# The first adjacency chunk is read, cast and stored in the operand stage of a four-layer graph kernel

## What was changed

Pieces 0 to 35 are loaded, cast and stored in operands0, in a ring of three buffers, on the queue and on ScalarE; read_and_sum0 begins with its first steps and with loads from piece 36 on. In operands0 the copies of the transposed tiles go from ScalarE to VectorE, ScalarE's four exponentials stand behind the cast of piece 18, and the stores of operands0 stand at given places between the stores of the pieces. SyncE waits at the end of operands0 for all stores of the pieces.

```diff
--- before.py
+++ after.py
@@ -50,9 +50,10 @@
     NPR = T // 2
     NQ1 = NC * NPR
     IDLE = 2
-    HB = T // 2
-    GB = 8 if HB % 8 == 0 else 4
-    NG = HB // GB
+    PIECE = N // 4
+    NPC = CT * 4
+    FIRST = NPC + 4
+    ALL = NC * NPC
     U0W = 3 * HEADS * HW
     R0W = 6 * HEADS * HW + T
 
@@ -80,6 +81,11 @@
     cols = dram("cols", [P, 5, T], F32)
 
     maskn_rows = maskn.rearrange("t p n -> (t p) n")
+
+    adj_t = adj.rearrange("(t p) n -> t p n", p=P)
+
+    def part_of(a, q):
+        return a[q // 4, :, (q % 4) * PIECE:(q % 4 + 1) * PIECE]
 
     def tiles(a):
         return a.rearrange("(t p) c -> p t c", p=P)
@@ -190,8 +196,19 @@
         dch, z_ok, e_ok, negs_ok, negs_tr, negs_cp, rows_st, r_ok, r_st, e_st = (
             sem("o_" + n) for n in ("dch", "z_ok", "e_ok", "negs_ok", "negs_tr", "negs_cp", "rows_st",
                                     "r_ok", "r_st", "e_st"))
+        RING = 3
+        raw = sb("o_raw", [P, RING, PIECE], I32)
+        one = sb("o_one", [P, RING, PIECE], BF16)
+        neg = sb("o_neg", [P, RING, PIECE], BF16)
+        xT = sb("o_xT", [P, 2, P], F32)
+        pT = ps("o_pT", [P, 2, SUB], F32)
+        pH = ps("o_pH", [P, 2, SUB], F32)
+        pT_ready, xT_ready, pH_ready, h_ready, cast_ok = (
+            sem("o_" + n) for n in ("pT_ready", "xT_ready", "pH_ready", "h_ready", "cast_ok"))
+        raw_in = [sem(f"o_ri{r}") for r in range(RING)]
+        neg_st = [sem(f"o_ns{r}") for r in range(RING)]
+        one_st = [sem(f"o_os{r}") for r in range(RING)]
         blk = block()
-        tensor, scalar, vector = project(blk, sem, ps, sb, "o", lambda t: X[:, t], Wx, P + 2 * HEADS, h, (loaded, 16 * 5), (w_ok, 1))
         TH = min(P, HEADS * T)
         NTR = HEADS * T // TH
 
@@ -202,23 +219,50 @@
             sp.dma_start(Wn[:], W0).then_inc(loaded, 16)
             sp.dma_start(sd[:, 0:1], src0.rearrange("a h d -> (h d) a")).then_inc(loaded, 16)
             sp.dma_start(sd[:, 1:2], dst0.rearrange("a h d -> (h d) a")).then_inc(loaded, 16)
-            sp.wait_ge(which_ok, 2)
-            sp.dma_start(rhs0[:, :, R0W - T:], which[:]).then_inc(which_st, 16)
-            for n in range(T // QT):
+
+            def load(q):
+                if q >= RING:
+                    sp.wait_ge(cast_ok, (q - RING + 1) * 2)
+                sp.dma_start(raw[:, q % RING], part_of(adj_t, q)).then_inc(raw_in[q % RING], 16)
+
+            def store(q):
+                sp.wait_ge(cast_ok, q * 2 + 2)
+                sp.dma_start(part_of(maskn, q), one[:, q % RING]).then_inc(one_st[q % RING], 16)
+                sp.dma_start(part_of(negn, q), neg[:, q % RING]).then_inc(neg_st[q % RING], 16)
+
+            def store_rhs(n):
                 sp.wait_ge(r_ok, n + 1)
-                sp.dma_start(rhs0[:, n * QT:(n + 1) * QT, :R0W - T], r3[:].rearrange("p t k c -> p t (k c)")).then_inc(r_st, 16)
-            sp.wait_ge(dcol_ok, 1)
-            sp.wait_ge(e_ok, 4)
-            sp.dma_start(ab0, e[:, 0:2]).then_inc(e_st, 16)
-            sp.dma_start(d0_cols, dcol[:]).then_inc(e_st, 16)
-            sp.wait_ge(negs_cp, NTR)
-            rr = rows[0:HEADS].rearrange("h (t p) -> (h t) p", p=P)
-            for n in range(NTR):
-                sp.dma_start(rr[n * TH:(n + 1) * TH], negsT[:TH, n]).then_inc(rows_st, 16)
+                sp.dma_start(rhs0[:, n * QT:(n + 1) * QT, :R0W - T], r3[:].rearrange("p t k c -> p t (k c)")
+                             ).then_inc(r_st, 16)
+
+            for q in range(RING - 1):
+                load(q)
+            for q in range(FIRST):
+                if q + RING - 1 < FIRST:
+                    load(q + RING - 1)
+                store(q)
+                if q == 2:
+                    sp.wait_ge(which_ok, 2)
+                    sp.dma_start(rhs0[:, :, R0W - T:], which[:]).then_inc(which_st, 16)
+                if q in (22, 26, 30, 34):
+                    store_rhs((q - 22) // 4)
+                if q == 24:
+                    sp.wait_ge(dcol_ok, 1)
+                    sp.wait_ge(e_ok, 4)
+                    sp.dma_start(ab0, e[:, 0:2]).then_inc(e_st, 16)
+                    sp.dma_start(d0_cols, dcol[:]).then_inc(e_st, 16)
+                if q == 25:
+                    sp.wait_ge(negs_cp, NTR)
+                    rr = rows[0:HEADS].rearrange("h (t p) -> (h t) p", p=P)
+                    for n in range(NTR):
+                        sp.dma_start(rr[n * TH:(n + 1) * TH], negsT[:TH, n]).then_inc(rows_st, 16)
             sp.wait_ge(rows_st, 16 * NTR)
             sp.wait_ge(e_st, 32)
             sp.wait_ge(which_st, 16)
             sp.wait_ge(r_st, 16 * (T // QT))
+            for r in range(RING):
+                sp.wait_ge(one_st[r], FIRST // RING * 16)
+                sp.wait_ge(neg_st[r], FIRST // RING * 16)
 
         @blk.gpsimd
         def _(pool):
@@ -227,14 +271,22 @@
 
         @blk.scalar
         def _(act):
-            scalar(act)
-            act.wait_ge(z_ok, 1)
-            nc.scalar.activation(e[:, 0], z[:, :, 0], ACT.Exp).then_inc(e_ok, 1)
-            act.wait_ge(z_ok, 2)
-            nc.scalar.activation(e[:, 1], z[:, :, 1], ACT.Exp).then_inc(e_ok, 1)
-            act.wait_ge(z_ok, 3)
-            nc.scalar.activation(e[:, 2], z[:, :, 0], ACT.Exp).then_inc(e_ok, 1)
-            nc.scalar.activation(e[:, 3], z[:, :, 0], ACT.Exp, scale=SLOPE).then_inc(e_ok, 1)
+            for q in range(FIRST):
+                r = q % RING
+                act.wait_ge(raw_in[r], (q // RING + 1) * 16)
+                if q >= RING:
+                    act.wait_ge(one_st[r], q // RING * 16)
+                    act.wait_ge(neg_st[r], q // RING * 16)
+                nc.scalar.copy(one[:, r], raw[:, r]).then_inc(cast_ok, 1)
+                nc.scalar.activation(neg[:, r], raw[:, r], ACT.Copy, bias=NEG, scale=-NEG).then_inc(cast_ok, 1)
+                if q == 18:
+                    act.wait_ge(z_ok, 1)
+                    nc.scalar.activation(e[:, 0], z[:, :, 0], ACT.Exp).then_inc(e_ok, 1)
+                    act.wait_ge(z_ok, 2)
+                    nc.scalar.activation(e[:, 1], z[:, :, 1], ACT.Exp).then_inc(e_ok, 1)
+                    act.wait_ge(z_ok, 3)
+                    nc.scalar.activation(e[:, 2], z[:, :, 0], ACT.Exp).then_inc(e_ok, 1)
+                    nc.scalar.activation(e[:, 3], z[:, :, 0], ACT.Exp, scale=SLOPE).then_inc(e_ok, 1)
 
         @blk.vector
         def _(dve):
@@ -253,7 +305,16 @@
             dve.wait_ge(w_mm, 1)
             link(nc.vector.tensor_copy(Wx[:, :P], pW[:, 0, :P]))
             nc.vector.tensor_copy(Wx[:, P:], pW[:, 1, :2 * HEADS]).then_inc(w_ok, 1)
-            vector(dve)
+            for n in range(T + 1):
+                if n < T:
+                    dve.wait_ge(pT_ready, n + 1)
+                    if n >= 2:
+                        dve.wait_ge(pH_ready, n - 1)
+                    nc.vector.tensor_copy(xT[:, n % 2], pT[:, n % 2, :P]).then_inc(xT_ready, 1)
+                if n:
+                    dve.wait_ge(pH_ready, n)
+                    nc.vector.tensor_copy(h[:, n - 1], pH[:, (n - 1) % 2, :P + 2 * HEADS]).then_inc(h_ready, 1)
+            dve.wait_ge(h_ready, T)
             s, d = h[:, :, P:P + HEADS], h[:, :, P + HEADS:]
             nc.vector.tensor_reduce(top[:], d.rearrange("p t h -> p h t"), AX.X, ALU.max).then_inc(top_ok, 1)
 
@@ -297,7 +358,18 @@
             pe.wait_ge(heads_ok, 1)
             nc.tensor.transpose(pW[:, 0, :P], Wn[:], ident[:])
             nc.tensor.matmul(pW[:, 1, :2 * HEADS], Wn[:], heads[:], start=True, stop=True).then_inc(w_mm, 1)
-            tensor(pe)
+            pe.wait_ge(w_ok, 1)
+            nc.tensor.transpose(pT[:, 0, :P], X[:, 0], ident[:]).then_inc(pT_ready, 1)
+            for n in range(T):
+                if n + 1 < T:
+                    if n:
+                        pe.wait_ge(xT_ready, n)
+                    nc.tensor.transpose(pT[:, (n + 1) % 2, :P], X[:, n + 1], ident[:]).then_inc(pT_ready, 1)
+                pe.wait_ge(xT_ready, n + 1)
+                if n >= 2:
+                    pe.wait_ge(h_ready, n - 1)
+                nc.tensor.matmul(pH[:, n % 2, :P + 2 * HEADS], xT[:, n % 2], Wx[:], start=True,
+                                 stop=True).then_inc(pH_ready, 1)
             pe.wait_ge(negs_ok, 1)
             nf = negs[:].rearrange("p h t -> p (h t)")
             for n in range(NTR):
@@ -310,9 +382,6 @@
     def read_and_sum0(sb, ps, sem, block):
         W2 = 2 * HEADS * HW
         RW = 3 * W2
-        PIECE = N // 4
-        NPC = CT * 4
-        LEAD = 4
         RING = 4
         STEPS = 4
         NI = T // STEPS
@@ -342,26 +411,19 @@
         neg_st = [sem(f"s_ns{r}") for r in range(RING)]
         one_st = [sem(f"s_os{r}") for r in range(RING)]
         blk = block()
-        adj_t = adj.rearrange("(t p) n -> t p n", p=P)
-        FIRST = NPC + LEAD
-        ALL = NC * NPC
-
         def piece_at(ch, j):
             q = FIRST + ch * NPC + j // 2
```

(41 more changed lines are left out.)

## The program it belongs to

```python
# x: (8192, 128) f32, adj: (8192, 8192) int32
def _L0_gnn_ref(x, adj, W, attn_src, attn_dst):      # 4 heads of 32
    h = (x @ W.T).reshape(n, H, HEAD_DIM)
    e_src = jnp.sum(h * attn_src, axis=-1)
    e_dst = jnp.sum(h * attn_dst, axis=-1)
    e = e_src[:, None, :] + e_dst[None, :, :]
    e = jax.nn.leaky_relu(e, negative_slope=NEG_SLOPE)
    e = jnp.where((adj == 0)[:, :, None], -jnp.inf, e)
    alpha = jax.nn.softmax(e, axis=1)
    return jnp.einsum('ijh,jhd->ihd', alpha, h).reshape(n, -1)

x = _layernorm(x + _L0_gnn_ref(x, adj, L0_gnn_W, L0_gnn_attn_src, L0_gnn_attn_dst), axis=-1)
x = _layernorm(x + _L1_gnn_ref(x, adj), axis=-1)                    # max over the neighbours
x = _layernorm(x + _L2_gnn_ref(adj, x, L2_gnn_attn), axis=-1)       # attention, dense weights
x = _layernorm(x + _L3_gnn_ref(x, L3_gnn_W, L3_gnn_a, adj, 8192), axis=-1)  # attention with a threshold
```

## Where the time went without the edit

| what | before |
|---|---|
| median of 3 runs | 11598.14 us |
| the profiled execution's own time | 11599.77 us |
| its span | 11597.9 us |
| TensorE busy | 9612.6 us (83%) |
| VectorE busy | 9626.6 us (83%) |
| ScalarE busy | 5035.9 us (43%) |
| mean granted TensorE clock | 0.934 of full speed |
| int32 adjacency pieces loaded | 256 of 1024 KB |
| 0/1 mask pieces stored | 256 of 512 KB |
| negated mask pieces stored | 256 of 512 KB |

### One profiled run, no edit

How to read it: one execution, slowest core, us unless ns; L and a number is a source line. 1 busy time by engine, 2 the same in 40 slices (tenths; PEclk the granted TensorE clock), 3 DMA queues, 4 the chain that set the end, 5 groups by cost and what they waited for, 6 DMA issues and landing times. The chain is left out here.

```text
span 11597.9 us, 312144 instructions
## 1 busy us (share of the span) xinstructions
PE 9612.6 (83%) x112903; PEld 7135.9 (62%) x112904; DVE 9626.6 (83%) x10885; ACT 5035.9 (43%) x4193; POOL 3.2 (0%) x6
## 2 busy tenths in 40 slices
PE   1588888888919999999999999965999947888884
PEld 0588888888904444444444444435999936888884
DVE  3577777778868888888888888878999969999996
ACT  3555555554201111111111111105999937888883
POOL 0000000000000000000000000000000000000000
PEclk6899999999959999999999999987999978999997
DMA  6999999998431111111111111113333327777774
GB/s 213 320 288 285 284 290 285 290 283 238 114 130 31 31 31 33 31 31 32 30 32 31 32 31 33 31 60 117 100 100 100 100 76 166 152 153 152 153 153 117
DMA packets 1983778, 1496.03 MB, mean 129 GB/s; under 512 B 1675042, under 2 KB 1808674, under 8 KB 1948452
## 3 DMA queue, kind: packets, MB, share of 16 engines
q1 hardware_dynamic: 1956644, 1467.15, 49.5%
q10 hardware_dynamic: 26752, 23.54, 0.7%
HBM read 747.97 MB, written 338.69 MB: 94 GB/s over the span
## 5 line engine op out<-in xcount | busy, mean ns | idle before, releaser
L755 PE MATMUL p_rowv<-p_hot,p_parts 128*128 x16920 | 3910.1, 382 | 96.4 <-issue 15.4
L755 PEld LDWEIGHTS p_rowv<-p_hot,p_parts 128*128 x16920 | 1654.2, 98 | 2295.8 <-issue 690.7
L831 DVE TENSOR_TENSOR p_best<-p_rowv,p_best x2050 | 2507.2, 1223 | 427.2 <-PE p_rowv L755 374.2
L435 DVE SCALAR_TENSOR_TENSOR p_s_m<-p_s_negs,p_s_d,p_s_mask 128x1024 bf16<-128x1024 f32 x1536 | 1881.1, 1280 | 746.1 <-DMA p_s_mask<-maskn 639.6
L809 ACT CAST p_order<-p_count 128x512 bf16<-128x512 f32 x1032 | 579.3, 588 | 3835.7 <-PE p_count L746 3835.7
L471 PE MATMUL p_s_acc<-p_s_rhs,p_s_m 128*128 128x66 bf16 x49152 | 2161.3, 193 | 22.1 <-issue 22.1
L1212 PE MATMUL p_acc<-p_vals,p_wT 128*128 128x128 f32 x16384 | 2048.0, 279 | 0.1
L1212 PEld LDWEIGHTS p_acc<-p_vals,p_wT 128*128 128x128 f32 x16384 | 1959.1, 196 | 1.0 <-ACT p_wT L1161 0.3
L471 PEld LDWEIGHTS p_s_acc<-p_s_rhs,p_s_m 128*128 128x128 bf16 x49152 | 1888.9, 97 | 24.0 <-issue 23.9
L822 DVE TENSOR_SCALAR p_hot<-p_order,p_turn 128x1024 bf16 x2820 | 1320.2, 480 | 246.1 <-issue 221.6
L466 PE MATMUL p_s_acc<-p_s_rhs,p_s_mask 128*128 128x132 bf16 x12288 | 1412.0, 223 | 0.9 <-issue 0.9
(11 more groups left out here) (203 smaller groups left out, 4169.0 us busy)
## 6 DMA issues: line engine op xcount, KB each, us to landing
p_s_raw<-in_adj SPq DMA_DIRECT2D x256, 1024.0 KB, 6.6
p_neg<-negn SPq DMA_DIRECT2D x512, 512.0 KB, 4.0
maskn<-p_s_one SPq DMA_DIRECT2D x256, 512.0 KB, 8.5
negn<-p_s_neg SPq DMA_DIRECT2D x256, 512.0 KB, 9.3
p_s_rhs<-rhs SPq DMA_DIRECT2D x512, 214.0 KB, 3.5
p_s_negs<-rows SPq DMA_DIRECT2D x8, 2048.0 KB, 15.7
rhs<-p_o_r SPq DMA_DIRECT2D x4, 3168.0 KB, 10.4
sums<-p_s_st ACTq DMA_DIRECT2D x8, 1584.0 KB, 16.5
```

The source lines that it names most:

```text
L435: nc.vector.scalar_tensor_tensor(m1[:, k % 2, hd], negs[:, ch % 2, hd], hd_cols[:, bass.ds(i * STEPS + k, 1), hd:hd + 1].rearrange("p a c ...
L755: last = nc.tensor.matmul(rowv[:, bass.ds(s % ROWS, 1), h].rearrange("p a c -> p (a c)"), parts[:, part, bass.ds(pair * 2 + side, 1)].rear ...
L831: nc.vector.tensor_tensor(cols_, rowv[:, bass.ds((s + ROWS - LAG) % ROWS, 1)].rearrange("p a h c -> p (a h c)"), cols_, ALU.max).then_inc( ...
```

## Measured

The kernel now needs 0.71% less time.

| | before | after |
|---|---|---|
| median | 11598.05 us (4 runs) | 11512.61 us (4 runs, 11506.77 to 11529.54) |
| ratio, 95% interval | | 0.9929 (0.9911 to 0.9946) |
| the profiled execution's own time | 11599.77 us | 11529.54 us |
| its span | 11597.9 us | 11527.8 us |
| first matmul of the sums | 388.65 us | 282.87 us |

The change gains 85 us by the medians, 0.7%. The profiled execution of after is the slowest of its four, so the 70 us between the two spans understate the gain.

A forecast was written before the change was run, and what follows sets the result against it. DMA engines were taken to bound the old cast stretch and the new operand stage: 258 us for the stage, then score rows, masks and barrier, first matmul at 283 rather than 388.65 us, total 11493 us, between 11470 and 11527 us.

The forecast's parts named there:

- the old stretch: End of operand stage to first matmul, before: DMA-bound, a piece every 4.9 us, share 1.02, 422 GB/s.
- The sum for the operand stage: Operand stage: x at 17 us, first piece 4, 36 pieces 178, operand stores 31, diagonal blocks 16, last stores 12: 258 us.
- the term for the store of the diagonal blocks: Operand stage: storing the 0/1 diagonal blocks adds 16 us to the DMA-bound sum.
- The VectorE chain: Operand stage: held until exponentials at about 128 us, needs 85 us more, ends near 234 us with store waits, under 258.
- The step that missed: Behind the first matmul: everything, with 220 pieces between the steps, is unchanged, so the whole 105 us reaches the end.
- The way to the other side: Operand stage: waits add up, it takes as long as both stages did, about 11630 us; chance 0.02 for slower by over 0.2%.

The follow-up runs named there:

- second comparison: The changed kernel, unaltered, measured once more beside the kernel before: 11490.95 us against 11586.92 us, ratio 0.9922 (0.9908 to 0.9935).

## Review

### Why the prediction was right, and where it missed

The main cause: 36 pieces of the adjacency, 75 MB of loads and stores, moved from a stretch in which only ScalarE and the DMA engines worked into the operand stage, whose DMA engines had stood at a share of at most 0.57 between 40 and 180 us. The first matmul of the sums comes at 282.87 us instead of 388.65 us, and the program takes 11512.61 instead of 11598.05 us; in a second comparison 11490.95 instead of 11586.92 us. The forecast was 11493 us, 105 us less. Moving the pieces alone, with the copies of the turned tiles left on ScalarE, gained 66.4 us; moving the copies alone gained nothing that could be measured (ratio 0.9998, 0.9989 to 1.0007).

- That the DMA engines bound both the old stretch and the new operand stage was right. In the changed stage they are at a share of 1.01 to 1.04 and 377 to 415 GB/s from 80 to 260 us, and ScalarE waits 113.6 us for loads. With 18.9 MB of further stores in the stage, the first matmul moved by 49 to 54 us and the gain fell to 43.6 us. The Trainium skill (DMA: Bandwidth & Descriptors, Measured) gives 425 GB/s for a core whose neighbour is idle, at loads of 16 MB issued from GpSimd. The 422 GB/s of the old cast stretch here, in pieces of 1 MB and 512 KB issued from SyncE, come near it.
- The sum for the operand stage hit the first matmul, 283 us forecast and 282.87 us measured, by two errors that cancel. The stage, with all stores landed, was put at 258 us and ended at 263.1 us; from there to the first matmul I counted 25 us and it took 19.8 us, since the score rows landed in 10.7 us and not in 15.7 us. In a second trace of the same kernel the first matmul came at 278.42 us. Within the stage the term for the store of the diagonal blocks was too small: it was put at 16 us and took 25.3 us to land, among the loads and stores of the pieces, and ScalarE stood 17.0 us behind it once.
- The VectorE chain, which I held to end near 234 us and so out of the way, ended at about 248 us. The queue waited 8.0 us in all for it, in four waits of at most 2.1 us, and the DMA share stayed over 1, so it was still off the path, but with little room. The exponentials behind piece 18 cost VectorE 74.6 us of standing; the transfers hid them.
- The step that missed is that everything behind the first matmul stays as it was, so that the whole gain reaches the end. I had counted what is cast before the first step, 36 pieces, and not what is loaded: before, the loads of pieces 36 to 38 stood ahead of the first step too, and after, they are issued at 278.69 us, behind three steps. Put ahead of the steps again, they held the first matmul back by 4 to 5 us and the total was the same within 3.1 us. So the lead at the first matmul, 105.8 us, holds 4 to 5 us that are only put off. What this is worth at the end is not shown: in the four traces with the loads behind the steps the first chunk took 348.7, 351.5, 352.1 and 355.4 us, in the three with the loads ahead 348.0 to 348.9 us, and the lead at the second chunk was 99.3 us in one trace of the change and 107.0 us in the other.
- The rest of the distance between 105 us and the 85 us first measured is at least in large part scatter. The first trace of after lost a further 10 us in the later chunks and 22 us in layer 1, whose code is the same; a second trace of the same kernel lost none of it (2421.2 us in the later chunks against 2424.4 before, 4286.9 in layer 1 against 4285.0), and its comparison gave 96 us. By the intervals the gain is 63 to 103 us in the first comparison and 75 to 107 us in the second, so the second leaves room for 105 us and the first just does not.
- The way to the other side, that a ring of three, one queue in program order and the late exponentials add up to a stage as long as both were, did not come about: loads still landed in 11.1 us at the median, and away from the stores of the operand and of the diagonal blocks the casts followed one another every 5 to 6 us.
- The copies on VectorE, for which the sum had no term, paid only together with the moved pieces. With them back on ScalarE, in front of its casts, the first cast began at 63.15 us instead of 21.08 us, the DMA engines moved 1 GB/s between 40 and 60 us, and the kernel took 29.6 us longer. In the kernel before, the same edit brought the first matmul forward by 9.7 us, and nothing to be measured at the end.

### What to carry to other kernels

Work that is bound by transfers can be put under a stage whose DMA share is low, and its price there is its bytes over the rate that the trace shows: the stage priced so ended 5 us later than forecast, of 258 us. Then ask which engine must take the first piece and what stands in its queue ahead of it: here 42 us of delay to the first cast moved the first matmul by 39 to 43 us. When a prologue is moved, count what had been issued ahead of the first step as well as what had been finished, and let a second trace say whether a difference in untouched stages is more than scatter.

### What the runs showed of the hardware

The store of the 0/1 diagonal blocks, 1 MB in rows of 128 bytes, holds all 16 DMA engines busy and moves little. The stretches of after around it show it:

```profile
43.00:50.00 7.00, 6.80 (x40) 4.76 (x41) 5.98 (x27) 0.84 (x1) 0.00 (x0) 1.00 1.45 73
50.00:56.00 6.00, 5.80 (x35) 3.92 (x34) 5.27 (x23) 0.00 (x0) 0.00 (x0) 1.00 1.28 66
```

```profile
34.02 19.23 SPq L226 DMA_DIRECT2D p_o_raw<-in_adj  x1
...
60.85 1.90 ACT L280 CAST p_o_one<-p_o_raw 128x2048 bf16<-128x2048 int32 x1 [17.01 <-DMA p_o_raw<-in_adj]
```

At 66 to 73 GB/s it runs at a sixth of the rate of the pieces, and the next issue of the queue, a load at 34.02 us, took 19.23 us; with the copies back on ScalarE, the load behind the same store, at 76.30 us, took 16.53 us. In the kernel before, this store, issued at 16.23 us, ran under the projection, landed in 16.4 us, and nothing waited for it. The Trainium skill (DMA: Bandwidth & Descriptors, Specifications) asks for transfers of 512 bytes or more for the full rate; the trace agrees with it in direction. Whether a later place for this store would win back part of the 17.0 us that ScalarE stood behind it was not tried.

An untouched stage of 4.3 ms (layer 1) took between 4277.8 and 4306.8 us in the seven traces of this document, with the same code and data, so differences of 20 us between two single traces say nothing about a change.
